# The layer norms' Newton chain on GpSimd instead of VectorE, in a cross-attention and expert kernel

## The chip, the cores and the metric

The kernel runs on one core of a Trainium2 chip. The metric is the device time of one execution, in microseconds; lower is better. Engines by their names in the profile: PE is TensorE, DVE VectorE, ACT ScalarE, POOL GpSimd, SP SyncE.

## The reference

A cross-attention layer and a mixture of experts, both behind a layer norm and with a residual, over `x` of 16 batches of 256 tokens of 256 features, with a context of 77 rows a batch.

```python
def _layernorm(x, axis=-1, eps=1e-05):
    m = jnp.mean(x, axis=axis, keepdims=True)
    v = jnp.var(x, axis=axis, keepdims=True)
    return (x - m) / jnp.sqrt(v + eps)
...
x = x + _L0_xattn_ref(_layernorm(x, axis=-1), ctx_1024, ctx_1024, ...)   # 16 heads of 16, softmax over 77 keys
x = x + _L0_ffn_ref(_layernorm(x, axis=-1), ...)   # 8 experts, top 2, silu(x @ gate) * (x @ up) @ down, 1024 wide
```

## The kernel before

The program has two phases. In the first, the 16 batches go through a software pipeline of six stages, one round for each step: a round handles batch `n` (load, sums of `x`), `a = n-1` (first norm, projections of queries and keys), `b = n-2` (the attention units), `c = n-3` (end of attention, output projection, residual), `r = n-4` (second norm, router) and `z = n-5` (scatter of the token rows to their experts' regions in memory). Rounds 0 to 5 are written out, rounds 6 to 15 are a loop over five iterations with two rounds in its body, rounds 16 and 17 are written out again, and `last_rounds` ends the phase together with the first three tiles of expert 0. In the second phase TensorE works off the experts' tiles of 128 rows.

Every engine has its own program in a fixed order written by hand, and they meet by semaphores. A round has eight units (`UNITS`), each a half pair of heads: TensorE makes a score, VectorE takes its maximum (`row_max`) and subtracts it (`probs`), ScalarE takes the exponential, TensorE turns the result, ScalarE copies it as fp16 (`pt_hi`), TensorE subtracts that from the turned one and ScalarE (in the last unit VectorE) writes the rest (`pt_lo`). All fp32 operands go through TensorE as such pairs of high and low fp16 parts. Work of the other stages is put between the units. In unit 6 TensorE takes up the first score of the next batch, and waits ahead of it for that batch's keys.

The keys' way: VectorE writes `k_full` and `v_full` early in a round; GpSimd splits them (`split_kv`: `k_parts`, `v_parts`); SyncE copies `k_parts` by eight transfers into the block diagonals `k_diag` (`spread_keys`), which the scores read.

The layer norms' way: VectorE's `bn_stats` sums `xin` (unit 3) and `x2` (unit 4) into `ln_stats`; the chain `statistics` starts behind unit 4, for batch `n`'s first norm and batch `c`'s second norm at once (four columns a partition, or two where one of them is missing): `bn_aggr` gives mean and variance in `ln_mv`, then 13 small instructions give the reciprocal root by a shift, a subtraction and three Newton steps (`ln_var`, `ln_tmp`, `ln_rstd`) and `ln_bias`. They stand one at a time between the units' instructions, and each waits for the one before by the semaphore `ln`. In the next round ScalarE's `norm` waits for the chain's last and writes `xn` (at unit 0) and `x2n` (at unit 2).

GpSimd's order in a round is `split_kv(a)`, `make_rows(r)` (low parts of `x2n` into `rows`, behind VectorE's high parts), `split_cx(n)`, four indirect scatters of `z`, of which the third and the fourth wait for the landing of the first and the second, and in rounds 2, 3 and 4 `split_expert`, which splits a third of expert 0's weights: four pieces of six instructions each.

Of the kernel before, what the change touches and what calls it, by code (L numbers as in the profile page):

```python
# [9 lines left out]
I32 = mybir.dt.int32  # L10
# [4 lines left out]
P = 128  # L15
# [6 lines left out]
NT = S // P  # L22
# [27 lines left out]
RSQRT_SEED = 0x5F3759DF  # L50
LN_STEPS = 1 + 3 + 9 + 1
SHORT = 2
# [39 lines left out]
def build(nc, x, ctx_t, w_q, b_q, w_k, b_k, w_v, b_v, w_o, b_o, router_w, gate_w, up_w, down_w, out):  # L92
# [4 lines left out]
    with ExitStack() as stack:  # L97
        def sb(name, shape, dt=F32):
            return stack.enter_context(nc.sbuf_tensor(name, shape, dt))
# [4 lines left out]
        def sem(name):  # L104
            return stack.enter_context(nc.semaphore(name))
# [35 lines left out]
        ln_var = sb("ln_var", [P, 2 * NT])  # L141
        ln_tmp = sb("ln_tmp", [P, 2 * NT])
        ln_rstd = sb("ln_rstd", [P, 2 * NT])
        ln_bias = sb("ln_bias", [P, 2 * NT])
# [133 lines left out]
        x2_summed = sem("x2_summed")  # L278
        ln = sem("ln")
        x2n_ready = sem("x2n_ready")  # L280
        x2_turned = sem("x2_turned")
# [128 lines left out]
        def of_act(u):  # L410

            return len([w for w in LOW_ON_ACT if w <= u])

        def pieces_at(e, j, s):
# [607 lines left out]
        def _(dve):  # L1022
# [10 lines left out]
            def prepare():  # L1033
                dve.memset(ln_mv[:], 0.0).then_inc(bias_ready, 1)
                dve.memset(bo_parts[:], 0.0).then_inc(bo_ready, 1)
                dve.memset(row_ones[:], WS).then_inc(bo_ready, 1)
                dve.wait_ge(bias_ready, 1)

            def prepare_first(n0):
# [27 lines left out]

            def statistics(m, n, c):


                cols = slice(0 if n else NT, 2 * NT if c else NT)
                var, tmp, rstd, bias, mv = ln_var[:, cols], ln_tmp[:, cols], ln_rstd[:, cols], ln_bias[:, cols], ln_mv[:, cols, :]
                done = 0

                def step(ins):
                    nonlocal done
                    ins.then_inc(ln, 1)
                    done += 1

                def settle():  # L1080

                    after(dve, ln, m.value(LN_STEPS, done))


                if n:
                    after(dve, x_summed, n.value(1, 1))
                if c:
                    after(dve, x2_summed, c.value(1, 1))
                apart(dve, passed)
                for at in range(2 * NT)[cols]:  # L1090
                    ins = dve.bn_aggr(ln_mv[:, at, :], ln_stats[:, at, :])

                step(ins)
                yield
                settle()
                step(dve.tensor_scalar(var, mv[:, :, 1], EPS, None, ALU.add))
                yield
                settle()
                step(dve.tensor_scalar(tmp.bitcast(I32), var.bitcast(I32), 1, None, ALU.logical_shift_right))
                yield  # L1100
                settle()

                if n:
                    after(dve, xn_ready, n.value(NT))
                if c:
                    after(dve, x2n_ready, c.value(NT))
                step(dve.tensor_scalar(rstd.bitcast(I32), tmp.bitcast(I32), -1.0, float(RSQRT_SEED), ALU.mult, ALU.add))
                for _ in range(3):
                    yield
                    settle()  # L1110
                    step(dve.tensor_tensor(tmp, rstd, rstd, ALU.mult))
                    yield
                    settle()
                    step(dve.scalar_tensor_tensor(tmp, tmp, -0.5, var, ALU.mult, ALU.mult))
                    yield
                    settle()
                    step(dve.scalar_tensor_tensor(rstd, tmp, 1.5, rstd, ALU.add, ALU.mult))
                yield
                settle()
                step(dve.scalar_tensor_tensor(bias, mv[:, :, 0], -1.0, rstd, ALU.mult, ALU.mult))  # L1120
                assert done == LN_STEPS

# [176 lines left out]
            def body(n, a, b, c, r, z):  # L1299
# [15 lines left out]
                if n and not b:  # L1315
# [13 lines left out]
                         4: [(c, lambda j: sum_x(j, 1, x2, x2_ready, 1, x2_summed)), (a, lambda j: low_q(j, j.plus % 2)),  # L1329
                             (m, lambda j: start(statistics(j, n, c)))],  # L1330
                         5: [(b, lambda j: normalize(j, 0))],
# [31 lines left out]
            def filling(n, a):  # L1363
# [10 lines left out]
                for k, _ in enumerate(statistics(n, n, None)):  # L1374
                    if k == LN_STEPS // 2:
                        low_q(a, a.plus % 2)
# [157 lines left out]
        def _(pool):  # L1534
# [15 lines left out]

            pool.memset(ones16[:], 1.0).then_inc(const_ready, 1)
            pool.iota(expert_i[:], pattern=[[1, E]], base=0, channel_multiplier=0).then_inc(const_ready, 1)
            pool.iota(region_i[:], pattern=[[REGION, E]], base=0, channel_multiplier=0).then_inc(const_ready, 1)
# [91 lines left out]
            def body(n, a, b, c, r, z):  # L1645
# [6 lines left out]
                if not a:  # L1652
                    if n:
                        write_pads()
                if z:
                    scatter(z, z.plus % 2, 2)
                if pieces := early_pieces(n):
# [60 lines left out]
```

## Time and profile before

| | |
|---|---|
| median of 3 runs | 893.01 us (892.72 to 893.22) |
| profiled execution | 892.8 us, of which the span of the trace 890.8 us |
| busy in the span | PE 94%, DVE 68%, ACT 54%, POOL 33% |
| mean granted TensorE clock | 0.989 |
| residual of one loop round to that of the next | 18.8 to 19.0 us |
| attention phase | to about 340 us; then the expert tiles |

The span runs from the first to the last instruction on the core; times in the rows are microseconds from its start. Busy shares are means over both phases, so a share says little about a stage.

### The profile page before, as it was taken

The page shows a single profiled execution, that of the slowest core. Times are in us where ns is not written, and L with a number is a line of the kernel's source. Part 1 is how long each engine was busy: PE and PEld are TensorE (multiplying, and loading weights), DVE is VectorE, ACT ScalarE, POOL GpSimd, SP SyncE. Part 2 cuts the span into 40 slices and gives each one's busy share as a digit, 9 for nine tenths or more (in the row PEclk, how much of TensorE's full clock was granted, in tenths as well). Part 3 has the DMA queues.
Part 4 walks back from the last instruction along what each step waited for, and adds up shares of the span by engine and source line. Part 5 has one row for each costly group of instructions (what it writes and reads, how often), then busy time and mean ns, then how long its engine had stood idle before and what let it go on. Part 6 is the DMA issues. An engine that isn't in the chain of part 4 may idle for free.

```text
span 890.8 us, 31885 instructions
## 1 busy us (share of the span) xinstructions
PE 837.9 (94%) x11936; PEld 767.2 (86%) x11936; DVE 604.0 (68%) x1932; ACT 477.8 (54%) x900; POOL 298.2 (33%) x427
## 2 busy tenths in 40 slices
PE   4999899999999998899999999999999999999995
PEld 3777777778778787899999999999999999999995
DVE  7789788888998867675575466457546657455452
ACT  5777787888888866453353344235334435333231
POOL 4799444434444355321122211222112221222212
PEclk9999999999999989999999999999999999999998
DMA  6311232222322463894373156236435632232221
GB/s 213 93 46 45 85 91 80 68 83 69 96 79 73 118 145 112 171 190 81 61 138 75 26 98 141 36 55 125 83 49 97 123 55 37 36 36 29 32 36 18
DMA packets 109875, 74.03 MB, mean 83 GB/s; under 512 B 66444, under 2 KB 99802, under 8 KB 109818
## 3 DMA queue, kind: packets, MB, share of 16 engines
q1 hardware_dynamic: 83898, 36.09, 17.1%
q0 software_dynamic: 13536, 19.85, 13.1%
q10 hardware_dynamic: 12384, 17.35, 8.1%
q8 instruction: 34, 0.56, 0.3%
q14 instruction: 23, 0.19, 0.1%
HBM read 36.27 MB, written 26.80 MB: 71 GB/s over the span
## 4 chain that ended last, share of the span: by engine, by line
PE 60%; issue 4%; DMA 4%; DVE 3%; ACT 2%; POOL 2%; SPq 0%; POOLq 0%; ACTq 0%; DVEq 0%
PE bank L564 13%; PE bank L565 13%; PE bank L566 13%; PE bank L759 6%; PE bank L761 6%; PE bank L760 6%; DMA expert_rows<-rows,slot_u 2%; DMA raw_tail<-expert_rows 1%; ACT pt_hi L878 1%; PE bank L633 1%; PE bank L640 1%; POOL expert_rows L1642 1%; POOL rows L1622 1%; ACT probs L872 0%; ACT xn L913 0%
## 5 line engine op out<-in xcount | busy, mean ns | idle before, releaser
L564 PE MATMUL bank<-xg,e_hi 128*128 128x128 f16 x2176 | 373.9, 220 | 2.9 <-DVE xg L1407 2.8
L566 PE MATMUL bank<-xg,e_lo 128*128 128x128 f16 x2176 | 373.9, 220 | 0.0
L565 PE MATMUL bank<-xg,e_hi 128*128 128x128 f16 x2176 | 373.9, 220 | 0.0
L1665 POOL DMA_INDIRECT out<-y_sb,tok_row x67 | 108.1, 1613 | 417.8 <-DVE y_sb L1427 393.2
L564 PEld LDWEIGHTS bank<-xg,e_hi 128*128 128x128 f16 x2176 | 213.6, 98 | 5.8 <-issue 2.2
L565 PEld LDWEIGHTS bank<-xg,e_hi 128*128 128x128 f16 x2176 | 213.7, 98 | 1.4
L566 PEld LDWEIGHTS bank<-xg,e_lo 128*128 128x128 f16 x2176 | 213.7, 98 | 0.0
L942 ACT ACTIVATE g_act<-bank 128x512 f32<-128x512 f32 x136 | 81.2, 597 | 216.1 <-PE bank L566 207.4
L1432 DVE SCALAR_TENSOR_TENSOR h_full<-bank,g_act 128x512 f32<-128x512 f32 x136 | 94.0, 691 | 114.5 <-ACT g_act L942 109.6
L759 PE MATMUL bank<-e_hi,h_hi 128*128 128x256 f16 x544 | 148.4, 273 | 3.6 <-DVE h_lo L1438 3.0
L760 PE MATMUL bank<-e_lo,h_hi 128*128 128x256 f16 x544 | 148.4, 273 | 0.0
L761 PE MATMUL bank<-e_hi,h_lo 128*128 128x256 f16 x544 | 148.4, 273 | 0.0
L947 ACT ACTIVATE h_hi<-h_full 128x512 f16<-128x512 f32 x136 | 85.7, 630 | 106.1 <-DVE h_full L1432 106.1
L1438 DVE TENSOR_TENSOR h_lo<-h_full,h_hi 128x512 f16<-128x512 f32 x136 | 94.4, 694 | 50.4 <-ACT h_hi L947 46.6
L905 ACT ACTIVATE pt_lo<-bank 77x512 f16<-77x512 f32 x112 | 66.2, 591 | 31.7 <-PE bank L640 30.0
L633 PE MATMUL bank<-ident,probs 128*77 128x128 f32 x512 | 79.0, 277 | 0.5 <-ACT probs L872 0.5
L1642 POOL DMA_INDIRECT expert_rows<-rows,slot_u x64 | 63.5, 992 | 47.2 <-DMA expert_rows<-rows,slot_u 26.6
L878 ACT ACTIVATE pt_hi<-bank 77x512 f16<-77x512 f32 x128 | 74.1, 579 | 0.1
L872 ACT ACTIVATE probs<-probs 128x308 f32<-128x308 f32 x128 | 58.1, 454 | 29.6 <-DVE probs L1168 28.6
L633 PEld LDWEIGHTS bank<-ident,probs 128*77 128x77 f32 x512 | 65.7, 149 | 7.1 <-ACT probs L872 0.8
L1162 DVE TENSOR_REDUCE row_max<-bank 128x4 f32<-128x308 f32 x128 | 59.8, 467 | 2.8 <-issue 1.6
L1168 DVE TENSOR_TENSOR probs<-bank,row_max 128x308 f32<-128x308 f32 x128 | 60.4, 472 | 1.4 <-PE bank L633 0.9
(184 smaller groups left out, 1666.4 us busy)
## 6 DMA issues: line engine op xcount, KB each, us to landing
e_stage<-in_gate_w ACTq DMA_DIRECT2D x24, 256.0 KB
e_stage<-in_up_w ACTq DMA_DIRECT2D x22, 256.0 KB
e_stage<-in_down_w ACTq DMA_DIRECT2D x20, 256.0 KB
expert_rows<-pads SPq DMA_DIRECT2D x8, 530.0 KB
xin<-in_x SPq DMA_DIRECT2D x16, 256.0 KB, 2.9
xres<-in_x SPq DMA_DIRECT2D x16, 256.0 KB
out<-x SPq DMA_DIRECT2D x16, 256.0 KB
k_diag<-k_parts SPq DMA_DIRECT2D x124, 9.6 KB, 1.9
```

The source lines that it names most:

```text
L564: pe.matmul(dst, a_hi(c), b_hi(c), start=c == 0, stop=False)
L565: pe.matmul(dst, a_hi(c), b_lo(c), start=False, stop=False)
L566: mm = pe.matmul(dst, a_lo(c), b_hi(c), start=False, stop=ends and c == chunks - 1)
L633: mm = pe.matmul(ps_probs[u % 2][0:KS, h * P:(h + 1) * P], probs[:, u % 2, h, :], ident[:], is_transpose=True, start=h == 0, stop=h == HG - 1)
L759: pe.matmul(ps_y[:, 0:D], h_hi[:, f, :], e_hi[:, parity, at:at + D], start=f == 0, stop=False)
L760: pe.matmul(ps_y[:, 0:D], h_hi[:, f, :], e_lo[:, parity, at:at + D], start=False, stop=False)
L761: mm = pe.matmul(ps_y[:, 0:D], h_lo[:, f, :], e_hi[:, parity, at:at + D], start=False, stop=f == FC - 1)
L878: act.activation(pt_hi[:, u % 2, :], ps_probs[u % 2][0:KS, :], ACT.Copy).then_inc(pt_hi_ready, 1)
L947: act.activation(h_hi[:, s * FS:(s + 1) * FS, :].rearrange("p f t -> p (f t)"), h_full[:, s, :], ACT.Copy).then_inc(h_hi_ready, 1)
L1432: dve.scalar_tensor_tensor(h_full[:, s, :], ps_up[s][:], H_DOWN, g_act[:, s, :], ALU.mult, ALU.mult).then_inc(h_ready, 1)
L1438: dve.tensor_tensor(h_lo[:, s * FS:(s + 1) * FS, :].rearrange("p f t -> p (f t)"), h_full[:, s, :], h_hi[:, s * FS:(s + 1) * FS, :].rearra ...
L1665: pool.indirect_dma_start(out, bass.IndirectOffsetOnAxis(tok_from[:], 0), y_from[:], None, compute_op=ALU.add).then_inc(added, 16)
```

## The change

In the rounds from 2 to 17 VectorE keeps `bn_aggr` (now `gather`, with a semaphore `ln_gathered` of its own) and GpSimd does the rest (`newton`), between its first two and its last two scatters. GpSimd's version has 16 instructions, since a multiplication and an addition of two tensors are two instructions there, with the constants 1.5 and -1 in a new tile `ln_const`. In the fill (rounds 0 and 1) and at the end (`last_rounds`) VectorE still does the chain by `newton` with its fused instructions. In both, the first steps are rewritten: the variance is multiplied by -0.5 right away, and the first guess of the root is made from that by one instruction, so the shift is gone and VectorE's chain has 12 instructions behind `bn_aggr`.

```diff
-LN_STEPS = 1 + 3 + 9 + 1
+LN_STEPS = 2 + 12 + 2
...
+        def newton(eng, m, n, c, fused):
...
+            after(eng, ln_gathered, m.value(1, 1))
+            settle()
+            apart(eng, passed)
+            step(eng.tensor_scalar(var, mv[:, :, 1], EPS, -0.5, ALU.add, ALU.mult))
+            yield
+            settle()
...
+            step(eng.tensor_scalar(rstd.bitcast(I32), var.bitcast(I32), -0.5, float(RSQRT_SEED - (1 << 30) - (1 << 22)), ALU.mult, ALU.add))
+            for _ in range(3):
+                yield
+                settle()
+                step(eng.tensor_tensor(tmp, rstd, rstd, ALU.mult))
+                yield
+                settle()
+                step(eng.tensor_tensor(tmp, tmp, var, ALU.mult))
+                yield
+                settle()
+                if fused:
+                    step(eng.scalar_tensor_tensor(rstd, tmp, 1.5, rstd, ALU.add, ALU.mult), 2)
+                else:
+                    step(eng.tensor_tensor(tmp, tmp, ln_const[:, 0, cols], ALU.add))
+                    yield
+                    settle()
+                    step(eng.tensor_tensor(rstd, tmp, rstd, ALU.mult))
...
-                             (m, lambda j: start(statistics(j, n, c)))],
+                             (m, lambda j: gather(j, n, c))],
...
+                m = n or (c and c + 3)
                 if z:
-                    scatter(z, z.plus % 2, 2)
+                    scatter(z, z.plus % 2, 2, range(NT))
+                if b and m:
+                    for _ in newton(pool, m, n, c, False):
+                        pass
+                if z:
+                    scatter(z, z.plus % 2, 2, range(NT, 2 * NT))
                 if pieces := early_pieces(n):
                     split_expert(pieces)
```

In the program written out ahead of the loop, GpSimd's rows at the end of round 2 are these before (`cx` is the context's split, `e_stage`, `e_hi`, `e_lo` are a piece of the expert's weights, `k_parts` opens round 3):

```order
L1590 TENSOR_TENSOR cx_lo<-cx,cx_hi 128x154
L1572 TENSOR_SCALAR e_stage<-e_stage 128x256 x2
L1576 CAST e_hi<-e_stage 128x256 x2
L1580 TENSOR_TENSOR e_lo<-e_stage,e_hi 128x256 x2
...
L1597 CAST k_parts<-k_full 128x154
```

and these after, on the same engine at the same place:

```order
L1618 TENSOR_TENSOR cx_lo<-cx,cx_hi 128x154
L439 TENSOR_SCALAR ln_var<-ln_mv 128x2
L448 TENSOR_SCALAR ln_rstd<-ln_var 128x2
L452 TENSOR_TENSOR ln_tmp<-ln_rstd 128x2
...
L470 TENSOR_TENSOR ln_tmp<-ln_mv,ln_rstd 128x2
L473 TENSOR_TENSOR ln_bias<-ln_tmp,ln_const 128x2
L1600 TENSOR_SCALAR e_stage<-e_stage 128x256 x2
L1604 CAST e_hi<-e_stage 128x256 x2
L1608 TENSOR_TENSOR e_lo<-e_stage,e_hi 128x256 x2
...
L1625 CAST k_parts<-k_full 128x154
```

The 16 instructions of the chain stand ahead of the round's four pieces, and the next round's `k_parts` behind both; rounds 3 and 4 read alike, with four columns.

In the loop, GpSimd's four scatters stood together before:

```order
L1590 TENSOR_TENSOR cx_lo<-cx,cx_hi 128x154
L83 REGISTER_ALU
L1642 DMA expert_rows<-rows,slot_u 36864x265 x2
L83 REGISTER_ALU
L1642 DMA expert_rows<-rows,slot_u 36864x265 x2
```

and have the chain between them after, each step with a register instruction for the value that it waits for:

```order
L1670 DMA expert_rows<-rows,slot_u 36864x265 x2
L83 REGISTER_ALU
L439 TENSOR_SCALAR ln_var<-ln_mv 128x4
L83 REGISTER_ALU x3
L448 TENSOR_SCALAR ln_rstd<-ln_var 128x4
...
L473 TENSOR_TENSOR ln_bias<-ln_tmp,ln_const 128x4
L83 REGISTER_ALU
L1670 DMA expert_rows<-rows,slot_u 36864x265 x2
```

So the last two scatters of a round now start behind the chain.

In the loop, VectorE's rows behind `bn_aggr` (units 5 and 6) were these before:

```order
L1091 BN_AGGR ln_mv<-ln_stats 128x2 x4
L83 REGISTER_ALU
L1162 TENSOR_REDUCE row_max<-bank 128x4
L83 ISA
L1096 TENSOR_SCALAR ln_var<-ln_mv 128x4
L1168 TENSOR_TENSOR probs<-bank,row_max 128x308
L83 REGISTER_ALU
L1099 TENSOR_SCALAR ln_tmp<-ln_var 128x4
L1179 RECIPROCAL inv_sum<-bank 128x16
```

and are these after:

```order
L1140 BN_AGGR ln_mv<-ln_stats 128x2 x4
L83 REGISTER_ALU
L1188 TENSOR_REDUCE row_max<-bank 128x4
L1194 TENSOR_TENSOR probs<-bank,row_max 128x308
L1205 RECIPROCAL inv_sum<-bank 128x16
```

The small instructions and the register instructions for their waits are gone from between the units' rows, down to `ln_bias` at the end of the round.

## Rows read from the trace of the kernel before

**Rows 1.** Page, part 2: GpSimd's busy tenths in 40 slices.

```profile
POOL 4799444434444355321122211222112221222212
```

**Rows 2.** Timeline of GpSimd, rounds 2 to 5: start us, us, engine, line, operation [idle before].

```profile
28.24 0.48 POOL L1590 TENSOR_TENSOR cx_lo<-cx,cx_hi 128x154 f16<-128x154 f32 x1
...
44.02 0.31 POOL L1597 CAST k_parts<-k_full 128x154 f16<-128x154 f32 x1
44.41 0.48 POOL L1600 TENSOR_TENSOR k_parts<-k_full,k_parts 128x154 f16<-128x154 f32 x1
...
62.02 0.31 POOL L1597 CAST k_parts<-k_full 128x154 f16<-128x154 f32 x1
...
65.03 1.55 POOL L1622 TENSOR_TENSOR rows<-x2n,rows 128x128 f16<-128x128 f32 x4 [0.94 <-DVE rows L1149]
...
67.37 0.48 POOL L1590 TENSOR_TENSOR cx_lo<-cx,cx_hi 128x154 f16<-128x154 f32 x1
...
83.16 0.32 POOL L1597 CAST k_parts<-k_full 128x154 f16<-128x154 f32 x1
```

**Rows 3.** Timeline of SyncE's queue, round 3: the spread of the keys.

```profile
45.05 5.67 SPq L363 DMA_DIRECT2D k_diag<-k_parts  x8
```

**Rows 4.** Timeline of TensorE, first score of a batch in rounds 3, 4, 5.

```profile
52.06 0.29 PE L564 MATMUL bank<-k_diag,q_hi 128*128 128x308 f16 x1 [0.88 <-DMA k_diag<-k_parts]
...
71.12 0.29 PE L564 MATMUL bank<-k_diag,q_hi 128*128 128x308 f16 x1 [0.74 <-DMA k_diag<-k_parts]
...
92.60 0.29 PE L564 MATMUL bank<-k_diag,q_hi 128*128 128x308 f16 x1 [2.40 <-issue]
```

**Rows 5.** Timeline of GpSimd, a loop round: its second scatter and the next `k_parts`.

```profile
225.06 0.97 POOL L1642 DMA_INDIRECT expert_rows<-rows,slot_u  x1 [0.30 <-issue]
...
232.41 0.31 POOL L1597 CAST k_parts<-k_full 128x154 f16<-128x154 f32 x1 [2.64 <-DVE v_full L1142]
```

**Rows 6.** Timeline of VectorE, the aggregates of rounds 2, 3 and 4.

```profile
30.98 0.24 DVE L1091 BATCH_NORM_AGGREGATE ln_mv<-ln_stats 128x2 f32<-128x6 f32 x2
...
50.35 0.37 DVE L1091 BATCH_NORM_AGGREGATE ln_mv<-ln_stats 128x2 f32<-128x6 f32 x4
...
69.04 0.37 DVE L1091 BATCH_NORM_AGGREGATE ln_mv<-ln_stats 128x2 f32<-128x6 f32 x4
```

**Rows 7.** GpSimd's groups by line, 110 to 290 us: count | busy us, mean ns | idle before.

```profile
L1609 POOL TENSOR_TENSOR v_parts<-v_full,v_parts 77x256 f16<-77x256 f32 x9 | 5.9, 656 | 0.7
L1590 POOL TENSOR_TENSOR cx_lo<-cx,cx_hi 128x154 f16<-128x154 f32 x10 | 4.8, 480 | 0.9
...
L1625 POOL TENSOR_SCALAR token_i<-token_i 128x2 int32<-128x2 int32 x9 | 2.0, 218 | 0.0
```

**Rows 8.** Timeline of VectorE, the same loop round, from unit 5 on.

```profile
224.45 0.44 DVE L1162 TENSOR_REDUCE row_max<-bank 128x4 f32<-128x308 f32 x1
224.81 0.16 DVE L1096 TENSOR_SCALAR ln_var<-ln_mv 128x4 f32<-128x4 f32 x1
224.93 0.48 DVE L1168 TENSOR_TENSOR probs<-bank,row_max 128x308 f32<-128x308 f32 x1
225.32 0.16 DVE L1099 TENSOR_SCALAR ln_tmp<-ln_var 128x4 int32<-128x4 int32 x1
225.39 0.25 DVE L1179 RECIPROCAL inv_sum<-bank 128x16 f32<-128x16 f32 x1
...
230.35 0.69 DVE L1173 TENSOR_TENSOR pt_lo<-bank,pt_hi 77x512 f16<-77x512 f32 x1 [0.19 <-ACT pt_hi L878]
```

**Rows 9.** Windows of TensorE: start and end, length, busy (instructions), granted clock, DMA.

```profile
94.00:95.00 1.00, 1.00 (x6) 0.50 0.00 0
```

**Rows 10.** Timeline of ScalarE, the same loop round: the first norm.

```profile
232.30 1.08 ACT L913 ACTIVATE xn<-xin,ln_bias,ln_rstd 128x256 f32<-128x256 f32 x2
```

**Rows 11.** Timeline of ScalarE, last norm of the attention phase.

```profile
337.51 1.09 ACT L913 ACTIVATE x2n<-x,ln_bias,ln_rstd 128x256 f32<-128x256 f32 x2 [0.95 <-DVE ln_bias L1120]
```

**Rows 12.** Timeline of GpSimd, last low parts of the rows.

```profile
339.15 2.00 POOL L1622 TENSOR_TENSOR rows<-x2n,rows 128x128 f16<-128x128 f32 x4 [5.12 <-DVE rows L1149]
```

More of the change, by code:

```diff
@@ L142, in build @@
         ln_tmp = sb("ln_tmp", [P, 2 * NT])
+        ln_const = sb("ln_const", [P, 2, 2 * NT])
         ln_rstd = sb("ln_rstd", [P, 2 * NT])
@@ L279, in build @@
         ln = sem("ln")
+        ln_gathered = sem("ln_gathered")
+        ln_set = sem("ln_set")
         x2n_ready = sem("x2n_ready")
@@ L412, in of_act, with ln_cols, step, settle @@
             return len([w for w in LOW_ON_ACT if w <= u])
+        def ln_cols(n, c):
+            return slice(0 if n else NT, 2 * NT if c else NT)
+        def newton(eng, m, n, c, fused):
+            cols = ln_cols(n, c)
+            var, tmp, rstd, bias, mv = ln_var[:, cols], ln_tmp[:, cols], ln_rstd[:, cols], ln_bias[:, cols], ln_mv[:, cols, :]
+            done = 0
+            def step(ins, of=1):
+                nonlocal done
+                ins.then_inc(ln, of)
+                done += of
+            def settle():
+                after(eng, ln, m.value(LN_STEPS, done))
+            after(eng, ln_gathered, m.value(1, 1))
[4 more added lines that the diff above has]
+            settle()
+            if n:
+                after(eng, xn_ready, n.value(NT))
+            if c:
+                after(eng, x2n_ready, c.value(NT))
+            apart(eng, passed)
+            step(eng.tensor_scalar(rstd.bitcast(I32), var.bitcast(I32), -0.5, float(RSQRT_SEED - (1 << 30) - (1 << 22)), ALU.mult, ALU.add))
[15 more added lines that the diff above has]
+                    step(eng.tensor_tensor(rstd, tmp, rstd, ALU.mult))
+            yield
+            settle()
+            if fused:
+                step(eng.scalar_tensor_tensor(bias, mv[:, :, 0], -1.0, rstd, ALU.mult, ALU.mult), 2)
+            else:
+                step(eng.tensor_tensor(tmp, mv[:, :, 0], rstd, ALU.mult))
+                yield
+                settle()
+                step(eng.tensor_tensor(bias, tmp, ln_const[:, 1, cols], ALU.mult))
+            assert done == LN_STEPS
         def pieces_at(e, j, s):
@@ L1037, in prepare @@
                 dve.wait_ge(bias_ready, 1)
+                dve.wait_ge(ln_set, 2)
             def prepare_first(n0):
@@ L1066, in sum_x, with gather @@
                 ins.then_inc(ready, 1)
[L1068 to L1082, printed above, removed]
+            def gather(m, n, c):
                 if n:
@@ L1088, in statistics @@
                     after(dve, x2_summed, c.value(1, 1))
+                after(dve, ln, m.value(LN_STEPS))
                 apart(dve, passed)
-                for at in range(2 * NT)[cols]:
+                for at in range(2 * NT)[ln_cols(n, c)]:
                     ins = dve.bn_aggr(ln_mv[:, at, :], ln_stats[:, at, :])
-                step(ins)
+                ins.then_inc(ln_gathered, 1)
+            def statistics(m, n, c):
+                gather(m, n, c)
                 yield
[L1095 to L1121, printed above, removed]
+                yield from newton(dve, m, n, c, True)
             def low_x(j):
@@ L1374, in filling @@
                 for k, _ in enumerate(statistics(n, n, None)):
-                    if k == LN_STEPS // 2:
+                    if k == 7:
                         low_q(a, a.plus % 2)
@@ L1551, in _ @@
             pool.memset(ones16[:], 1.0).then_inc(const_ready, 1)
+            pool.memset(ln_const[:, 0], 1.5).then_inc(ln_set, 1)
+            pool.memset(ln_const[:, 1], -1.0).then_inc(ln_set, 1)
             pool.iota(expert_i[:], pattern=[[1, E]], base=0, channel_multiplier=0).then_inc(const_ready, 1)
```

## The prediction

> **What bounds the kernel now.** I read the slices of the page first, then GpSimd's timeline, then the places where TensorE stands still, and last one steady round of VectorE. In the slices GpSimd is busy 70 to 90% and more in the second to fourth slice (22 to 89 us) and 40% behind them [rows 1]; the reader should see that the attention rounds are two different stages. In rounds 2 to 4 GpSimd also splits the first expert's weights (`split_expert`, four pieces a round), and its timeline has no gap: `cx_lo` of round 2 ends at 28.24 + 0.48 = 28.72, the pieces follow at once, and `k_parts` of rounds 3, 4 and 5 start at 44.02, 62.02 and 83.16, none of them with a wait ahead of it [rows 2]. `k_parts` is what SyncE spreads into `k_diag` by eight transfers (45.05 to 50.72 in round 3) [rows 3], and `k_diag` is what the first score of the next batch reads. TensorE waits for exactly this: 0.88 us at 52.06, 0.74 us at 71.12, and 2.40 us at 92.60 [rows 4]; the third wait has no releaser by name, but of the waits ahead of that matmul the spread is the only one that can still be open there. So in rounds 3 to 5 a microsecond later on GpSimd is a microsecond later on TensorE, and the chain GpSimd, SyncE, TensorE sets the time. In the rounds from 6 on nothing waits for `k_diag`: GpSimd itself waits 2.64 us for VectorE ahead of `k_parts` [rows 5], and VectorE, ScalarE and TensorE hand units to each other.
>
> **The change, early rounds.** The moved chain stands on GpSimd in every round that has a batch in its units, from round 2 on, ahead of `split_expert`, as the order shows. So it is queued in front of the very work that is late. Three terms.
>
> *A wait, once.* The first GpSimd step needs the aggregates of VectorE. Those of round 2 end at 30.98 + 0.24 = 31.22 [rows 6], GpSimd is there at 28.72 [rows 2]: 31.22 - 28.72 = 2.5 us, in which it now stands and before had begun a piece. In round 3 they end at 50.72 [rows 6], and GpSimd only begins its `k_parts` at 51.2; in round 4 they end at 69.41 + 7.2 = 76.6 and it gets there as long behind its `k_parts` as before (67.37 + 0.48 - 62.02 = 5.8 us), less the 0.94 us wait that goes, at 73.9 + 4.9 = 78.8 (these starts are worked out below). No wait there.
>
> *The chain itself.* 16 instructions, each waiting for the one before. No GpSimd instruction of four elements a partition in float is in the trace. The nearest: a TENSOR_SCALAR of two elements takes 218 ns; TENSOR_TENSOR takes 480 ns for 154 elements and 656 ns for 256, which is 1.7 ns an element and about 0.21 us for four [rows 7]. From the end of one to the start of a dependent next I take 44.41 - (44.02 + 0.31) = 0.08 us [rows 2]. A step is then 0.29 us, 16 are 4.6, and with the additional waits ahead of the first two I take **4.7 us**. Bounds: below, as short as VectorE's small instructions with no gap, 0.16 us a step [rows 8], 2.6 us; above, twice VectorE's 0.16 and the gap, 0.40 us a step, 6.4 us. I stay near the middle because the rows of GpSimd itself are the nearest.
>
> The Trainium skill, GPSIMD Engine Reference, section 4.1 (Engine selection), keeps elementwise work on VectorE and puts GpSimd at about twice the time for two inputs. By that a step would be the upper bound, and the whole would come to the 917 us of the second rival.
>
> *What is given back.* In round 4 GpSimd waited 0.94 us for `rows` of VectorE at 65.03 [rows 2]. It comes there later now, and that wait goes: -0.9.
>
> So `k_parts` is late by 2.5 + 4.7 = 7.2 in round 3 (51.2), by 11.9 in round 4 (73.9) and by 11.9 + 4.7 - 0.9 = **15.7 us** in round 5 (98.9). TensorE waited at each of these places already, so the first score of round 5 moves from 92.60 to 108.3, the whole lateness. These are not three losses to be added: each wait contains the one before. The pieces themselves have no reader until the rounds are over.
>
> TensorE's granted clock is 0.50, the lower of its two levels, from 94 to 95 us, behind the 2.40 us in which it stood [rows 9]. The longer waits of rounds 3 and 4 may bring the same, but what TensorE loses there ends inside the next wait, and round 5 has its slow stretch already. Nothing, with 1 us as the upper bound.
>
> **The change, steady rounds.** There are 12 from round 6 to 17. VectorE loses 13 small instructions. Each took 0.07 us of its queue (0.12 ahead of a dependent one): `ln_tmp` at 225.32 is followed by `inv_sum` at 225.39 [rows 8]. But `ln_var` stands between `row_max` (224.45) and the shift that needs its result (224.93): 0.48 us is the time of `row_max` and its signal anyway, and that place is free. What counts is which of them delays another engine. The one ahead of `inv_sum` does: `att` behind it releases TensorE. At 230.35, when all 13 are over, VectorE stands 0.19 us waiting for ScalarE's `pt_hi` [rows 8], so the moved instructions between lay beside work of ScalarE that ended later. I take 0.07 us for sure and 0.1 as the mean, since in the second body of the loop the chain stays on VectorE longer: 12 x 0.1 = **-1.2**. Bounds 0 and 0.3 a round.
>
> On GpSimd the second scatter ends at 225.06 + 0.97 = 226.03; the chain goes to 226.08 + 4.7 = 230.8 [rows 5], and ScalarE's norm that reads it starts at 232.30 [rows 10]. The cover is 1.5 us, enough for steps up to 0.39 us. The third and fourth scatter then end at about 233.3 instead of 229.8 and `k_parts`, at 232.41 before, starts 0.9 us later; no one waited for the spread in these rounds, and I cost it at nothing. Behind that GpSimd has a wait for `rows` of several microseconds in each round, so nothing piles up.
>
> **Fill and end.** The two chains that stay on VectorE in the fill lose one instruction (the shift), but ScalarE is at other work when they end: nothing. At the end ScalarE waits 0.95 us for `ln_bias` at 337.51 [rows 11], so the last chain's missing instruction counts, -0.2. GpSimd's two late scatters of round 17 have 5.12 us of waiting behind them at 339.15 [rows 12] to vanish in.
>
> **Sum**, against the profiled execution's own time of 892.8 us (span 890.8 and 2.0 around it; the median of the runs is 893.01): 892.8 + 15.7 - 1.2 - 0.2 = **907.1**, in round figures 907, 1.6% slower. What this measurement can tell from no change is about 0.2%, 1.8 us.
>
> **The rivals.**
>
> *VectorE's relief outweighs (faster).* If every steady round is bound by VectorE, 13 instructions at 0.12 us are worth up to 1.6 us a round, 12 x 1.6 = 19: 892.8 + 15.7 - 19.2 - 0.2 = 889.1. It is decided at 15.7 / 12 = 1.3 us a round; between 1.16 and 1.46 it would be no change. For it: VectorE's queue has hardly a gap from 224.45 to 230. Against it: the 0.19 us wait for ScalarE at 230.35 [rows 8]. 7% for faster, 4% for no change.
>
> *Dear steps.* At 0.40 us a step, the chain is 6.4 and with the additional waits 6.5 us. The early rounds cost 2.5 + 19.5 - 0.9 = 21.1, and in the steady ones the chain ends at 226.08 + 6.5 = 232.58, 0.28 us behind the norm's 232.30, which delays ScalarE and by it TensorE: 12 x 0.28 = 3.4. 892.8 + 21.1 + 3.4 - 0.2 = 917.1. For it: 16 dependent instructions leave the engine's front end nothing to hide behind; against it: 218 ns and 0.08 us. 17%. GPSIMD Engine Reference of the Trainium skill, named above, speaks for this case.
>
> *Cheap steps.* At 0.16 us with the waits 2.7 us: 2.5 + 8.1 - 0.9 = 9.7, and 892.8 + 9.7 - 1.2 - 0.2 = 901.1. No row of GpSimd is as short as that. 12% for 0.16 to 0.24.
>
> **How the numbers follow.** The forecast's own case, steps of 0.24 to 0.34 us (4.0 to 5.5 us a chain), gives 892.8 + 2.5 - 0.9 - 1.4 = 893.0 plus three chains: 905 to 909.5, 60%. With cheap steps below (to 901) and half of the dear ones above (to 917) it holds 8 in 10; 900.5 also takes in 0.3 us a round of VectorE's relief with rather cheap steps. Slower by over 0.2%: 60 + 17 + 12 = 89%.
>
> **What would show it.** `k_parts` of rounds 3, 4 and 5 near 51, 74 and 99 us; waits of TensorE ahead of the first score of about 8, 5.5 and 6 us in these rounds (0.88 + 7.2; 0.74 + 4.7; 2.40 + 3.8); 16 GpSimd rows from `ln_var` to `ln_bias` of 4.7 us in all; from round 6 on rounds as long as before or 0.1 us shorter, ScalarE's norm not waiting for the chain, and the expert tiles unchanged. The prediction is wrong if TensorE doesn't wait longer for `k_diag` in rounds 3 to 5, if steady rounds get shorter by a microsecond, or if the norm's row names `ln_bias` as what it waited for in the loop.

## The result and the profile after

The changed kernel takes 908.15 us (905.79 to 911.01, 8 runs) against 893.12 us before (891.27 to 893.79, 8 runs): a ratio of 1.0171, 95% interval 1.0155 to 1.0188, so 15.0 us slower. Its profiled execution took 911.5 us (span 909.7).

On the page of the changed kernel, GpSimd's busy tenths and TensorE's granted clock in 40 slices:

```profile
POOL 4688855666656655331222221222221122222112
PEclk8979899999999999999999999999999999999998
```

GpSimd's full stretch is one slice longer than before [rows 1], and the attention rounds behind it are mostly at 50 to 60% instead of 40%. Apart from the last slice, the clock falls below 0.9 only in the first, the third and the fifth, so the early rounds are the place to look. Timeline of GpSimd there (start, us, engine, line, operation, idle before):

```profile
31.85 0.19 POOL L439 TENSOR_SCALAR ln_var<-ln_mv 128x2 f32<-128x2 f32 x1 [2.53 <-DVE ln_mv L1140]
32.25 0.19 POOL L448 TENSOR_SCALAR ln_rstd<-ln_var 128x2 int32<-128x2 int32 x1 [0.21 <-POOL ln_var L439]
...
36.08 0.20 POOL L473 TENSOR_TENSOR ln_bias<-ln_tmp,ln_const 128x2 f32<-128x2 f32 x1
...
51.57 0.31 POOL L1625 CAST k_parts<-k_full 128x154 f16<-128x154 f32 x1
...
74.20 0.30 POOL L1625 CAST k_parts<-k_full 128x154 f16<-128x154 f32 x1
...
76.42 1.54 POOL L1650 TENSOR_TENSOR rows<-x2n,rows 128x128 f16<-128x128 f32 x4
...
99.26 0.31 POOL L1625 CAST k_parts<-k_full 128x154 f16<-128x154 f32 x1
```

These answer to [rows 2]. GpSimd waits 2.53 us for the aggregates, the chain lasts from 31.85 to 36.28, the wait ahead of `rows` in round 4 is gone, and `k_parts` starts 7.55, 12.18 and 16.10 us later than before. TensorE, its longest waits for work of GpSimd from 50 to 110 us, answers to [rows 4]:

```profile
59.01 0.42 PE L626 MATMUL bank<-k_diag,q_hi 128*128 128x308 f16 x1 [8.08 <-DMA k_diag<-k_parts]
...
78.01 0.62 PE L751 MATMUL bank<-ident,rows 128*128 128x128 f16 x8 [2.03 <-POOL rows L1650]
...
83.59 0.29 PE L626 MATMUL bank<-k_diag,q_hi 128*128 128x308 f16 x1 [3.31 <-issue]
...
103.07 0.62 PE L751 MATMUL bank<-ident,rows 128*128 128x128 f16 x8 [2.83 <-POOL rows L1650]
...
107.80 0.41 PE L626 MATMUL bank<-k_diag,q_hi 128*128 128x308 f16 x1 [1.97 <-issue]
```

The first score of round 5 has moved from 92.60 to 107.80, by 15.2 us, which is the whole loss. In rounds 4 and 5 a part of it is now waited for elsewhere: TensorE stops at GpSimd's `rows` (the turn of `x2`, L751) before it comes to the score.

Steady rounds: VectorE's residual of round 6 and of round 16, first of the kernel before, then of the changed one.

```profile
108.21 0.69 DVE L1197 SCALAR_TENSOR_TENSOR x<-bank,xres 128x512 f32<-128x512 f32 x1 [0.55 <-PE bank L678]
...
296.95 0.69 DVE L1197 SCALAR_TENSOR_TENSOR x<-bank,xres 128x512 f32<-128x512 f32 x1 [0.83 <-PE bank L678]
```

```profile
123.48 0.69 DVE L1223 SCALAR_TENSOR_TENSOR x<-bank,xres 128x512 f32<-128x512 f32 x1 [0.94 <-PE bank L740]
...
311.14 0.69 DVE L1223 SCALAR_TENSOR_TENSOR x<-bank,xres 128x512 f32<-128x512 f32 x1 [0.83 <-PE bank L740]
```

Ten rounds take 188.74 before and 187.66 after: 0.11 us a round is gained. The changed kernel is 15.27 us late at the first pair and 14.19 at the last. In the loop the chain is done before it is needed. GpSimd:

```profile
221.66 0.20 POOL L439 TENSOR_SCALAR ln_var<-ln_mv 128x4 f32<-128x4 f32 x1
...
226.08 0.20 POOL L473 TENSOR_TENSOR ln_bias<-ln_tmp,ln_const 128x4 f32<-128x4 f32 x1
227.08 1.01 POOL L1670 DMA_INDIRECT expert_rows<-rows,slot_u  x1 [0.80 <-issue]
```

and ScalarE's norm that reads it:

```profile
227.90 1.08 ACT L975 ACTIVATE xn<-xin,ln_bias,ln_rstd 128x256 f32<-128x256 f32 x2
```

The chain ends at 226.28, the norm starts 1.62 us later and names no wait; in the other of the two rounds in the loop's body it starts 1.46 to 1.50 us later. In the shorter round 17 there is no such cover:

```profile
336.66 1.09 ACT L975 ACTIVATE x2n<-x,ln_bias,ln_rstd 128x256 f32<-128x256 f32 x2 [0.52 <-POOL ln_bias L473]
```

The profiled execution lies 3.4 us above the median. It is 12.7 us later than before at the last residual of the attention phase and 18.7 us at the end; in between VectorE waited for two transfers of expert rows:

```profile
390.18 0.29 DVE L1433 COPY xg<-raw 128x512 f16<-128x512 f16 x1 [1.77 <-DMA raw<-expert_rows]
...
400.32 0.29 DVE L1433 COPY xg<-raw 128x512 f16<-128x512 f16 x1 [2.43 <-DMA raw<-expert_rows]
```

The whole stretch from 330 to 430 us holds 5.4 us of such waits here, 1.8 us in the profile of before. From the last residual to the end this execution takes 564.6 us; the kernel before and the twelve experiments below take 557.6 to 560.2 in theirs, among them the two that also have the chain on GpSimd in all rounds from 2 on (558.8 and 558.0). So the 6 us behind the attention phase belong to this execution and not to the change.

### The profile page after: what moved, and what is told of

It reads as the page before. It is cut to its first block, busy times and chain, and to the rows that moved or that the text cites. A ratio compares the mean times of both kernels' runs of the same rounds, so it can differ in the third digit from the quotient of the medians.

```text
span 909.7 us, 32050 instructions
## 1 busy us (share of the span) xinstructions
PE 843.2 (93%) x11936; PEld 772.0 (85%) x11936; DVE 578.6 (64%) x1721; ACT 479.0 (53%) x900; POOL 352.0 (39%) x685
## 4 chain that ended last, share of the span: by engine, by line
PE 56%; DMA 5%; issue 2%; ACT 2%; DVE 1%; POOL 1%; POOLq 0%; ACTq 0%; SPq 0%; DVEq 0%
PE bank L626 13%; PE bank L627 13%; PE bank L628 13%; PE bank L821 6%; PE bank L822 6%; PE bank L823 6%; DMA expert_rows<-rows,slot_u 2%; DMA raw<-expert_rows 1%; DMA raw_tail<-expert_rows 1%; ACT pt_hi L940 0%; POOL expert_rows L1670 0%; ACT probs L934 0%; POOLq L484 0%; PE bank L702 0%; DVE e_lo L1322 0%
## 5 line engine op out<-in xcount | busy, mean ns | idle before, releaser
L1188 DVE TENSOR_REDUCE row_max<-bank 128x4 f32<-128x308 f32 x128 | 59.8, 467 | 14.8 <-PE bank L628 13.2
```

## The experiments

The theory: in rounds 2 to 4 GpSimd's queue paces TensorE, and what it does or waits for more there is the loss, while the later rounds gain 0.1 us each. The main rival: the later rounds or the end pay part of it. A helper chooses in which rounds the chain is on GpSimd; elsewhere VectorE does it in the rewritten form of 12 instructions:

```
+        def on_pool(m):
+            if m.reg is not None:
+                return True                                   # the loop, rounds 6 to 15
+            return True if m.plus >= B else m.plus in (5,)    # 16 and 17; 2 to 5
...
-                             (m, lambda j: gather(j, n, c))],
+                             (m, lambda j: gather(j, n, c) if on_pool(j) else start(statistics(j, n, c)))],
...
-                if b and m:
+                if b and m and on_pool(m):
```

### Where the loss is made

**Not on GpSimd at all** (`on_pool` always False).

> The whole chain on VectorE in every round, in the rewritten form of 12 instructions; GpSimd has none of it. Theory (the loss is the chain's place on GpSimd in rounds 2 to 4): 892.9 us, between 892 and 893.3, since one instruction of 13 less is worth at most 0.07 us a round and 0.2 at the end. Rival (the rewritten first steps cost something by themselves): above 894.

Measured: 893.76 us, ratio 1.0011 (0.9994 to 1.0029), half a microsecond above what I expected and below the rival's. The rewritten steps by themselves make no difference that can be told, so they are no part of the loss.

**Steady rounds alone** (the helper as shown).

> Rounds 2, 3 and 4 have the chain on VectorE (12 instructions), all later rounds on GpSimd as in the change. Theory (the whole loss is made in rounds 2 to 4): 892.0 us, between 891 and 893, that is the kernel before less 0.1 us in each of some 12 steady rounds; the first scores of rounds 3 to 5 near 52, 71 and 93 us. Rival (the steady rounds or the end also pay, as the profile of the change with 18.7 us at the end against 14.2 in the loop could mean): 895 to 898.

Measured: 891.87 us, ratio 0.9993 (0.9979 to 1.0007). The loss is gone when rounds 2 to 4 are put back. At the first scores of rounds 3 and 5 TensorE waits 1.55 and 2.03 us, where the kernel before has 0.88 and 2.40 [rows 4]; the 0.74 us of round 4 aren't there:

```profile
52.52 0.41 PE L632 MATMUL bank<-k_diag,q_hi 128*128 128x308 f16 x1 [1.55 <-DMA k_diag<-k_parts]
...
92.97 0.29 PE L632 MATMUL bank<-k_diag,q_hi 128*128 128x308 f16 x1 [2.03 <-DMA k_diag<-k_parts]
```

The row of round 5 names `k_diag`, as the prediction had read it where [rows 4] has no name. From the residual of round 6 to that of round 16 its shift against before goes from +0.37 to -0.80 us: the gain of 0.12 us a round is there, but the whole kernel shows no difference outside the interval.

**Early rounds alone** (`m.plus in (2, 3, 4)`, else False).

> Only rounds 2, 3 and 4 have the chain on GpSimd; from round 5 on it stays on VectorE. Theory: the loss of the change without the steady saving of about 1.1 us, so 909.2 us, between 908 and 911, with k_parts of rounds 3, 4 and 5 at 51.5, 74 and 99 us. Rival (the later rounds and the end pay a part of the loss): 903 to 906.

Measured: 908.55 us, ratio 1.0177 (1.0152 to 1.0202). The three early rounds make the whole loss by themselves. `k_parts` starts at 51.55, 74.19 and 99.27 us. The rival falls with these two runs: no part of the loss is left for the later rounds or the end.

### What it is made of

**One piece ahead of the chain.**

```
-                if b and m:
+                if pieces:
+                    split_expert(pieces[:1])
+                if b and m and on_pool(m):
...
-                if pieces := early_pieces(n):
-                    split_expert(pieces)
+                if pieces:
+                    split_expert(pieces[1:])
```

> As the change, but in rounds 2 to 4 one of the four pieces of the expert's weights (3.8 us) stands ahead of the chain and three behind it. Theory (the lateness is the sum of what GpSimd does and waits for, whatever its order): only the 2.5 us wait of round 2 vanishes, all else stays, so the change less 2.5, near 905.6 us (904.5 to 907), k_parts of round 3 near 49 us. Rival (the lateness comes from the chain ending late and holding up the norm on ScalarE): slower than the change, above 909, since the chain ends 1.3 to 3.8 us later.

Measured: 905.97 us, ratio 1.0149 (1.0121 to 1.0177), 2.2 us below the change. GpSimd:

```profile
33.28 0.19 POOL L445 TENSOR_SCALAR ln_var<-ln_mv 128x2 f32<-128x2 f32 x1
...
49.55 0.31 POOL L1631 CAST k_parts<-k_full 128x154 f16<-128x154 f32 x1
```

The wait for the aggregates is gone and `k_parts` comes 2.0 us earlier than at 51.57, and 1.9 us earlier in rounds 4 and 5; the rest of the loss stays, although every chain ends later. So the order only decides the wait, and the sum of GpSimd's work the rest.

**Round 2 alone** (`m.plus in (2,)`, else False).

> Only round 2 has its chain on GpSimd; all others are on VectorE. Theory (each lateness passes through to the end unless a later wait of GpSimd swallows it): the wait of 2.5 us and the chain of 4.4 us less the 0.9 us wait of round 4, +6.0 over the kernel with all chains on VectorE, so 899 us (898 to 901), with k_parts of rounds 3, 4 and 5 late by 7, 7 and 6 us. Rival (a single late round is caught up in the next): below 896.

Measured: 900.59 us, ratio 1.0103 (1.007 to 1.0137), 6.8 us above the kernel with all chains on VectorE. `k_parts` of rounds 3, 4 and 5 start 8.1, 8.1 and 8.9 us later than in the run without any chain on GpSimd: 2.92 us of waiting for the aggregates, 4.42 us of chain, and 0.7 us by which GpSimd's round 2 starts later in this execution (`cx_hi` at 28.91 against 28.17). GpSimd doesn't catch up. The 0.9 us that I let vanish in round 4 stayed: in this run GpSimd waits 1.93 us there (1.14 without the chain), since VectorE's rows are as late as GpSimd. TensorE is 8.7 us late at the first score of round 5 (101.20 against 92.54), but only 6.65 at the residual of round 6. The windows behind these two scores, first without the chain, then with it in round 2 (start and end, length, busy of PE, PEld, DVE, ACT and POOL, granted clock, DMA), differ in TensorE's clock:

```profile
92.00:98.00 6.00, 5.46 (x51) 4.39 (x52) 2.87 (x19) 2.75 (x6) 1.92 (x2) 0.50 0.49 155
...
101.00:107.00 6.00, 5.43 (x83) 4.78 (x84) 4.17 (x23) 3.14 (x8) 2.00 (x3) 1.00 0.49 146
```

Behind a wait of 2.36 us TensorE worked at the lower clock in the one execution, behind 2.14 us at full clock in the other. At half the clock it did 2.7 us less work in that window, which accounts for the 2.0 us by which the lateness shrinks. So that 6.8 us lie near my 6.0 is in part luck.

**Round 4 alone** (`m.plus in (4,)`, else False).

> Only round 4 has its chain on GpSimd. Theory: the chain of 4.5 us and nothing else, since the 0.9 us wait lies ahead of it and stays, +4.5, so 897.5 us (896.5 to 898.5), k_parts of rounds 3 and 4 in place, that of round 5 late by 4.5. Rival (TensorE's 2.4 us wait of round 5 holds cover that the row does not name): 894 to 896.

Measured: 901.08 us, ratio 1.011 (1.0076 to 1.0145): 7.3 us above the kernel with all chains on VectorE where I expected 4.5. GpSimd:

```profile
70.85 0.20 POOL L445 TENSOR_SCALAR ln_var<-ln_mv 128x4 f32<-128x4 f32 x1 [1.79 <-DVE ln_mv L1146]
...
90.72 0.31 POOL L1631 CAST k_parts<-k_full 128x154 f16<-128x154 f32 x1
```

Both my figure and the rival's were wrong. In the change GpSimd comes late to round 4 and the aggregates are there; with rounds 2 and 3 undisturbed it comes early and waits 1.79 us for them. The rows of the kernel before hold most of this wait: GpSimd is through with `cx_lo` at 67.85 [rows 2], the aggregates end at 69.41 [rows 6], 1.6 us later. Behind the chain, `k_parts` is 7.0 us later than in the run without any chain on GpSimd (83.68): 1.79 of wait, 4.49 of chain, and 0.76 by which GpSimd's wait for `rows` ahead of both is longer in this execution (1.90 against 1.14). The wait for the aggregates is thus paid in the first late round, whichever that is, and the losses of single rounds don't add up: 6.8 and 7.3 us for two of them, 14.8 for all three, which would leave 0.7 us for the chain of round 3.

### The cover in the steady rounds

Here rounds 2 to 4 stay on VectorE, and the chain is made longer by products that are computed again:

```
+                for _ in range(1 + EXTRA):
+                    settle()
+                    step(eng.tensor_tensor(tmp, mv[:, :, 0], rstd, ALU.mult))
+                    yield
```

**Four more instructions.**

> Rounds 2 to 4 on VectorE, later ones on GpSimd with a chain made longer by 4 instructions that repeat a product (20 in all, +1.1 us). Theory (the steady rounds have about 1.6 us of cover between the chain's end and the norm): no change against the same without the four, 892 us (891 to 893.3). Rival (GpSimd's queue is as tight in the loop as in the early rounds): +1.1 in 12 rounds, 905.

Measured: 894.21 us, ratio 1.0018 (0.9999 to 1.0037), 2.3 us above the run without the four, outside what I expected. The loop's rounds but one (19.30) have the same 18.75 and 18.81 us as without them, so the cover is there. The cost lies in round 17, 1.45 us, and behind it, 0.92 us to the last residual. From residual to residual round 17 takes 18.27 instead of 16.82 us, as VectorE waits ahead of `rows` for the landing of the scatters that stand behind the chain:

```profile
313.66 0.43 DVE L1184 CAST rows<-x2n 128x512 f16<-128x512 f32 x1 [2.87 <-DMA expert_rows<-rows,slot_u]
```

And the norm behind round 17 waits for the chain itself:

```profile
324.99 1.09 ACT L984 ACTIVATE x2n<-x,ln_bias,ln_rstd 128x256 f32<-128x256 f32 x2 [1.11 <-POOL ln_bias L482]
```

The first is a cover that the prediction had not looked at: the third and fourth scatter are later too, and the buffer that they read is written again in the next round. The change itself doesn't meet it; VectorE waits for ScalarE's `x2n` there, as before.

**Twelve more instructions.**

> The same with 12 repeated instructions (28 in all, +3.3 us). Theory: the chain ends 1.7 us behind the place where the norm starts now, in each of some 12 rounds, +20 us, so about 912 us (905 to 916), with ScalarE's norm naming ln_bias as what it waited for. Rival (the norm is not on TensorE's path in the loop): 893 to 896.

Measured: 920.67 us, ratio 1.0326 (1.0294 to 1.0359), above my range. ScalarE in a loop round:

```profile
226.93 1.09 ACT L984 ACTIVATE xn<-xin,ln_bias,ln_rstd 128x256 f32<-128x256 f32 x2 [1.79 <-POOL ln_bias L482]
```

The norm now waits for the chain in the loop, and the rival falls. In the later half of the loop a round takes 20.73 us against 18.78, 1.95 more where 3.3 - 1.62 = 1.7 was expected; the earlier rounds of the loop vary from 19.5 to 22.7, and from the residual of round 17 to the last it takes 22.44 us against 17.71 in the run without repeated instructions. So the cover of the steady rounds lies between 1.1 and 3.3 us, and the chain of the change stays within it.

### What GpSimd's early rounds can hold

The twelve pieces of expert 0's weights are spread over four rounds instead of three:

```
-EARLY_AT = (2, 5)
+EARLY_FROM, EARLY_PIECES = 2, (0, 3, 7, 10, 12)
```

**The kernel before with it.**

> The kernel before with nothing changed but the spread of the pieces, 3, 4, 3 and 2 over rounds 2 to 5. Theory: the waits of 0.88, 0.74 and 2.40 us go, 893.0 - 4.0 = 889.0 us (887.5 to 890.5); against the run with the loop's chains on GpSimd about 1 us more. Rival (round 6 becomes late instead): 891 to 894.

Measured: 894.48 us, ratio 1.0022 (1.0007 to 1.0037): not the gain that I expected, but 0.2% slower, hardly more than can be told at all. At the residual of round 6 it is 3.84 us ahead of before, at that of round 7 0.54 behind. TensorE between the two:

```profile
107.14 0.62 PE L687 MATMUL bank<-ident,rows 128*128 128x128 f16 x8 [1.68 <-POOL rows L1620]
...
112.06 0.30 PE L562 MATMUL bank<-k_diag,q_hi 128*128 128x308 f16 x1 [2.65 <-DMA k_diag<-k_parts]
```

The theory's first half holds (the waits of rounds 3 to 5 go), and the rival takes the gain back: with two pieces behind the four scatters of round 5 GpSimd is late for round 6 instead.

**The loop's chains on GpSimd with it** (`on_pool` True in the loop alone).

> The chain on GpSimd in the loop's rounds alone (6 to 15), on VectorE in rounds 2 to 5, 16 and 17; the twelve pieces of the expert's weights spread as 3, 4, 3 and 2 over rounds 2 to 5 instead of 4, 4 and 4 over 2 to 4. Theory (GpSimd's queue paces rounds 3 to 5, and nothing but its length): TensorE's waits ahead of the first scores go (1.55 and 2.03 us without the spread), and 0.5 us of the last norm's wait, 891.9 - 3.6 - 0.5 = 887.8 us (886.5 to 889.5). Rival (the two pieces in round 5, beside four scatters, make round 6 late instead): 890 to 893.

Measured: 892.97 us, ratio 1.0005 (0.9993 to 1.0016), as the rival has it. The same turn: 2.75 us ahead of before at the residual of round 6, 1.06 behind at that of round 7.

**The change with it.**

> The change as it is (chain on GpSimd in rounds 2 to 17) with the pieces spread as 3, 4, 3 and 2 over rounds 2 to 5. Theory: k_parts of round 3 at 47.8, of round 4 at 70.3, of round 5 at 92 and of round 6 near 112 us against 99.8 before, so still some 9 to 12 us late, 902 us (899 to 905): the chain's 4.5 us a round find no room in GpSimd's rounds. Rival (the spread alone makes room for the chain): 890 to 894.

Measured: 904.42 us, ratio 1.0135 (1.0117 to 1.0153), `k_parts` at 47.62, 70.50, 91.55 and 115.36. The spread doesn't make room for the chain; round 6 came 3.4 us later than I worked out, again by round 5's pieces.

**The pieces of round 5 in GpSimd's waits.** On top of the loop's chains and the spread, one piece stands ahead of `make_rows` and one between the second and the third scatter:

```
+                if z and pieces:
+                    split_expert(pieces[:1])
                 if r:
                     make_rows(r, rows_at(r))
...
+                if z and pieces:
+                    split_expert(pieces[1:])
                 if z:
                     scatter(z, z.plus % 2, 2, range(NT, 2 * NT))
```

> As the loop's chains on GpSimd with the pieces spread as 3, 4, 3 and 2, but the two pieces of round 5 stand in GpSimd's waits: one ahead of make_rows (a wait of 2.94 us for VectorE's rows there), one between the second and the third scatter (2.85 us for the landing). Theory (only what sticks out of a wait counts, 0.9 and 1.0 us, and GpSimd has 3.5 us to spare ahead of the next k_parts): round 6 isn't late, the 3.8 us gained up to round 5 are kept, 893.0 - 3.8 = 889.2 us (888 to 890.5), 0.3 to 0.5% below the kernel before. Rival (rows or the scatters, now later, hold up TensorE instead): 892 to 894.

Measured: 890.42 us against 892.26 of the kernel before beside it, ratio 0.9983 (0.997 to 0.9997): the only version whose whole interval lies below the kernel before, by 0.17%, about what can be told at all. The time lies in the theory's range, but not for the theory's reason. GpSimd:

```profile
92.53 1.71 POOL L1604 TENSOR_SCALAR e_stage<-e_stage 128x256 f32<-128x256 f32 x2
...
98.93 0.33 POOL L1629 CAST k_parts<-k_full 128x154 f16<-128x154 f32 x1
...
106.68 1.55 POOL L1654 TENSOR_TENSOR rows<-x2n,rows 128x128 f16<-128x128 f32 x4 [5.61 <-DVE rows L1179]
```

`k_parts` of round 6 is at 98.93 instead of 103.69, GpSimd has 5.61 us to spare behind it, and no wait for `k_diag` is left on TensorE. But the 3.8 us aren't kept: at the residual of round 6 the kernel is 0.15 us behind before. The windows (start and end, length, busy of PE, PEld, DVE, ACT and POOL, granted clock, DMA) show a new loss between the residuals of rounds 5 and 6:

```profile
96.00:100.00 4.00, 2.66 (x41) 2.10 (x38) 3.83 (x13) 2.13 (x5) 3.44 (x6) 0.98 0.21 68
100.00:104.00 4.00, 4.00 (x31) 3.41 (x32) 3.36 (x13) 2.79 (x7) 0.99 (x3) 0.59 0.36 96
```

TensorE is idle for 1.3 us of the first window (0.3 us without this edit), in which its score at 97.89 waits 1.01 us for VectorE's `probs`, and in the second its clock is at 0.59 (1.00 without), which is 1.6 us less work. That is 2.7 of the 2.9 us between 2.75 ahead without this edit and 0.15 behind with it. So GpSimd is out of the way and VectorE is the late one; the rival had named the wrong place. VectorE's rows say why. Two steps of its chain and `k_full`, first without this edit, then with it:

```profile
94.05 0.16 DVE L463 SCALAR_TENSOR_TENSOR ln_rstd<-ln_tmp,ln_rstd 128x4 f32<-128x4 f32 x1
94.32 0.16 DVE L472 SCALAR_TENSOR_TENSOR ln_bias<-ln_mv,ln_rstd 128x4 f32<-128x4 f32 x1
...
96.19 0.49 DVE L1164 TENSOR_SCALAR k_full<-bank,bk 128x77 f32<-128x77 f32 x2
```

```profile
95.16 0.66 DVE L463 SCALAR_TENSOR_TENSOR ln_rstd<-ln_tmp,ln_rstd 128x4 f32<-128x4 f32 x1
95.93 0.54 DVE L472 SCALAR_TENSOR_TENSOR ln_bias<-ln_mv,ln_rstd 128x4 f32<-128x4 f32 x1
...
97.76 0.48 DVE L1164 TENSOR_SCALAR k_full<-bank,bk 128x77 f32<-128x77 f32 x2
```

The piece that now stands between the scatters (from 92.53 to 96.44) runs beside VectorE's chain of that round. Five of the chain's last six steps take 2.40 us together instead of 0.78, and `k_full` comes 1.57 us later, 0.4 of which were there ahead of these steps. By these rows, the piece that no longer holds up the keys holds up VectorE; no run moved it alone.

What this version gains, it gains in the loop, 0.12 us a round like the run with the steady rounds alone: it is 1.06 us ahead of before at the residual of round 16. At the last residual it is 0.25 us ahead of that run (330.43 against 330.68), whose pieces stand where they were. The gain is that of the loop's chains on GpSimd; that the pieces pay in the waits is not shown.

## Why the prediction was right, and where it was not

*The bound.* Right: the three early rounds alone make the whole loss (908.55 us), the others none (891.87 us).

*The wait, once.* 2.5 us predicted, 2.53 measured, and 2.2 us come back where a piece stands ahead of the chain. That it is paid once is a matter of who comes late: in round 4 alone it is there again with 1.79 us.

*The chain.* 4.7 us predicted; 4.43 us in round 2 and 4.5 in rounds 3 and 4. A step takes 0.20 us and the next starts 0.27 to 0.28 us behind it, where 0.21 and 0.08 gave 0.29; the third `k_parts` at 99.26 against the 98.9 worked out holds a start of GpSimd's round 2 that was 0.62 us later in this execution (`cx_hi` at 28.46 against 27.84, behind a wait for the landing of `cx`). In the loop the chain takes 4.6 to 4.7 us. The dear and the cheap steps both fall.

GPSIMD Engine Reference of the Trainium skill, section 4.1 (Engine selection), with its factor of about two for two inputs would have given 917 us, by the prediction's estimate. For tiles of four elements the rows don't agree: 0.20 us on GpSimd against 0.15 to 0.16 on VectorE, a factor of 1.3, and 908 us.

*What is given back.* The 0.94 us wait of round 4 is gone (76.42 has none).

*The waits of TensorE.* Here a step was wrong, where they arise: "waits of TensorE ahead of the first score of about 8, 5.5 and 6 us". It is 8.08, 3.31 and 1.97. In rounds 4 and 5 a late GpSimd is met first at `rows`, which I had costed only as GpSimd's own wait: 2.03 and 2.83 us, so 5.34 and 4.80 in all. The sum is untouched, as both wait for the same queue and the later of them ends at the same time; but whoever repaired only the keys' way would have met the other.

*TensorE's clock.* It is at its lower level in the stretch behind the long wait of round 3, as the windows of the changed kernel show (start and end, length, busy of PE, PEld, DVE, ACT and POOL, granted clock, DMA):

```profile
51.00:52.00 1.00, 0.00 (x0) 0.00 (x0) 0.97 (x4) 0.73 (x3) 0.92 (x3) 1.00 0.00 0
58.00:59.00 1.00, 0.00 (x0) 0.02 (x1) 0.00 (x0) 0.00 (x0) 0.76 (x5) 0.50 0.23 69
59.00:60.00 1.00, 0.99 (x12) 0.68 (x13) 0.03 (x1) 0.00 (x0) 1.00 (x2) 0.50 0.95 241
```

As predicted it adds nothing here. Behind the waits of round 4 it is at 0.50 from 84 to 86 and 0.66 from 86 to 88 us, and TensorE comes later to the waits of round 5, which are 4.80 us where 6 were predicted. Behind the first score of round 5 both kernels lose about the same work: before, at 0.69, 0.50 and 0.50 in the three microseconds from 93 us and 0.80 from 96 to 98, 1.7 us; after, at 0.50 from 108 to 110 and 0.69 from 110 to 112, 1.6 us. So the kernel is 15.2 us late at that score and 15.27 at the residual of round 6. As a bound 1 us was narrow: the run with round 2 alone has no such stretch, and that is worth some 2 us there.

*From the keys to the score.* The prediction passes the whole lateness of `k_parts` on, 15.7 us. It was 16.1, and the way from `k_parts` to the first score of round 5 was shorter, 8.54 us against 9.44, so 15.2 arrive. Why it was shorter no run shows. That 15.2 lies so near 15.7 is in part luck.

*Steady rounds.* 0.1 us a round predicted, 0.11 measured, and the relief of VectorE turns into a wait: for ScalarE's `pt_hi` it stands 9.9 us from 110 to 290 us, 0.8 before. That rules out the rival in which VectorE's relief outweighs. The cover ahead of the norm was worked out as 1.5 us and is 1.46 to 1.62.

*The end.* Only half right. The last chain on VectorE has one instruction less, but its gain of 0.2 us can't be told, and for round 17 I had looked at the scatters and not at the norm: ScalarE waits 0.52 us for the chain there. Even so this stretch is shorter than before, 17.18 us against 18.68 from the residual of round 17 to the last; why was not tried.

*The sum.* 907.1 predicted, 908.15 measured. The difference of 1 us is within the spread of the changed kernel's own runs, which is 5.2 us wide; that of the kernel before is 2.5 us in the eight runs beside it and 7.2 us (888.95 to 896.17) in 23 others, so the width says nothing about the change. In the profiled execution the attention phase alone is 12.7 us late, 14.3 by the prediction's terms, and the expert tiles, which were to be unchanged, take 6.2 us more. The waits for expert rows at 390 and 400 us differ from one execution to the next, and no run here varied them alone; how much of the 15.0 us between the medians comes from there is open. With the early rounds alone, 15.6 us late at the last residual and 15.6 us slower, nothing is left for them.

## What to carry to other kernels

Before work is moved to an engine that is idle on average, look at its queue in each stage: what counts is whether anything behind the new place is waited for, and then nearly every microsecond of work and of new waits is paid, in each round in which the engine paces. A wait that the moved work brings is hidden only where the engine comes late anyway, so its price must be worked out anew for each arrangement. If an engine paces only some rounds, work of its queue that is put into the next round only moves the late place (here from round 5 to round 6); put into the engine's waits it freed the keys here, but slowed VectorE beside it, and no net gain is shown.

## What the runs showed of the hardware that was not expected

A chain of 16 dependent GpSimd instructions of two or four elements a partition runs at 0.27 to 0.28 us from start to start, the same for both widths. The exception is the second step, 0.40 to 0.42 us behind the first in the early rounds and 0.54 us in the loop.

Some of VectorE's small instructions were dearer in the early rounds than in the loop: in the kernel before two of the chain took 0.53 and 0.60 us, where [rows 8] has 0.16.

```profile
74.22 0.16 DVE L1111 TENSOR_TENSOR ln_tmp<-ln_rstd 128x4 f32<-128x4 f32 x1
74.41 0.53 DVE L1114 SCALAR_TENSOR_TENSOR ln_tmp<-ln_tmp,ln_var 128x4 f32<-128x4 f32 x1
74.98 0.60 DVE L1117 SCALAR_TENSOR_TENSOR ln_rstd<-ln_tmp,ln_rstd 128x4 f32<-128x4 f32 x1
```

GpSimd subtracts two tiles (`e_lo`, two instructions of about 0.65 us) from 74.26 to 75.56 at that time, and each of VectorE's two ends at about the time that one of these does. SBUF — State Buffer of the Trainium skill, section Who interferes with whom, says that a VectorE instruction with two inputs in SBUF contends with a GpSimd instruction that reads SBUF; the two rows agree with it. The last run agrees too: with a piece of GpSimd's moved beside them, the same steps went from 0.16 to 0.66 and 0.54 us. In the kernel before nothing shows that it cost time, as GpSimd's queue set the pace there; in the last run it did.
